# Residual bias of the last group on TensorE, its copies on ScalarE, and the seventh group's counts added by TensorE

### Which function is being tuned?

```python
x_ctx = qdgat(x)                                   # four rounds
h  = x_ctx + out_proj(mha(x_ctx))                  # 16 heads of 8
x1 = layernorm(h, ln1_g, ln1_b)
gp = softmax(x1 @ w_group + b_group)               # 4 groups, the largest is taken
ep = softmax(x1 @ w_expert[g] + b_expert[g])       # 2 experts in it, the larger is taken
e  = 2 * argmax(gp) + argmax(ep[g])
y  = relu(x1 @ w1[e] + b1[e]) @ w2[e] + b2[e]
out = x + layernorm(x1 + max(gp) * max(ep[g]) * y, ln2_g, ln2_b)
```

### What was edited?

Thirteen fillers are put into the first four steps of attention on TensorE. The residual of the last group's four batches gets its bias by a matmul before the wait for the heads, and ScalarE copies the sum. The last three links of the seventh group's routing, which add its counts for the last group, are left out; `rank` of the last group adds the seventh group's choices itself, from a second buffer of `oh_h`. The sums over the first 13 tiles (`first_taken`) go from VectorE to GpSimd, behind the steps, and the operations of the first table are spread over steps 26 to 29. In `scatter` and in the sends the increment of `passed` goes to another wait.

```diff
-        oh_h = sb("oh_h", [128, GB, EXPERTS], BF16)
+        oh_h = sb("oh_h", [128, 2, GB, EXPERTS], BF16)
+        GAPS = {-1: 5, 0: 2, 1: 3, 2: 3}
+            def taken_ends():
+                pool.wait_ge(S("table_ready"), 2)
...
+                pool.tensor_scalar(t_base[:, :], C("tile")[:, 0:LATER], taken[:, 0:1], float(N), ALU.add, ALU.mult)\
+                    .then_inc(S("taken_chain"), 1)
             def rest(k):
                 if k == 1:
+                    taken_ends()
                     norm1_power(G - 1)
...
-                    pool.wait_ge(S(f"in_tile{t % RING}"), turn_of(t, RING))
-                    pool.wait_ge(S("fin_ready"), t + 1).then_inc(S("passed"), 1)
+                    pool.wait_ge(S(f"in_tile{t % RING}"), turn_of(t, RING)).then_inc(S("passed"), 1)
+                    pool.wait_ge(S("fin_ready"), t + 1)
...
             def residual(v):
+                last = v >= B - GB
+                if last:
+                    pe.matmul(HB, C("ident")[:, 0:1].broadcast_to([128, N]),
+                              rowv[:, RCOLS["bo"][0]:RCOLS["bog"][1]], start=True, stop=False)
+                    pe.matmul(HB, ctx_t[:, v * N:(v + 1) * N], cst[:, 0:D + LOGITS], start=False, stop=False)
                 pe.wait_ge(S("ot_ready"), v + 1)
...
             def rank(p, counted):
+                hot = oh_h[:, p % 2, :, :]
+                older = range(GB) if p == G - 1 else ()
...
+                    for b in older:
+                        pe.matmul(Y1[:, GT // 2:GT // 2 + EXPERTS], ones_h[:, :], oh_h[:, 1 - p % 2, b, :],
+                                  start=False, stop=False)
...
+            def fill(u):
+                room = HB if u < GB else Y0
+                for _ in range(GAPS.get(u, 0)):
+                    pe.matmul(room[:, 0:D], C("before"), C("ones"), start=True, stop=True)
...
+                if u == -1:
+                    pe.wait_ge(msg_evac, STEPS + 1)
+                fill(u)
                 if batch(u + LEAD):
                     pe.wait_ge(S("tops_ready"), 2 * (u + LEAD) + 1)
...
-                    pe.wait_ge(S("route_chain"), (G - 2) * ROUTE + SUM_LINK)
+                    pe.wait_ge(S("route_chain"), chain(G - 2, RANK_LINK))
                     rank(G - 1, True)
...
-                if u == B - 3:
-                    first_taken()
...
+                if u == B - GB - 2:
+                    first_full(0)
                 if u == B - GB - 1:
-                    first_full()
-                    first_ends()
-                if u == B - GB:
-                    first_rows()
+                    first_full(2)
+                if u == B - GB + 1:
+                    tile_ends(FIRST)
+                    tile_rows(0, FIRST)
...
-                    route(G - 2, range(SLOT_LINK, ROUTE))
...
+            def residual_out(v):
+                if v == B - GB:
+                    act.wait_ge(S("lgr_ready"), G - 2)
+                act.wait_ge(S("h_mm"), v + 1)
+                act.activation(h_s[:, (G - 1) % 2, v % GB, :], HB, ACT.Copy).then_inc(S("h_ready"), 1)
...
+                if u == B:
+                    residual_out(B - GB)
             def rest(k):
                 if k == 0:
+                    residual_out(B - 3)
                     heads_turned(B - 2)
                 if k == 1:
                     heads_turned(B - 1)
+                    residual_out(B - 2)
+                    residual_out(B - 1)
                     norm1_out(G - 2)
```

More of the change, by code:

```diff
@@ L404, in build, with chain @@
         ROUTE = 21
+        def chain(p, n):
+            return p * ROUTE + n if p < G - 1 else (G - 2) * ROUTE + SLOT_LINK + n
         HOT_LINK, DIFF_LINK, RANK_LINK, SLOT_LINK, SUM_LINK = 11, 12, 13, 18, 21
@@ L697, in scatter @@
                 if b == 0:
-                    pool.wait_ge(S("route_chain"), p * ROUTE + SLOT_LINK)
-                    pool.wait_ge(S("row_x1"), p + 1).then_inc(S("passed"), 1)
-                pool.wait_ge(S("row_ids"), p * GB + b + 1)
+                    pool.wait_ge(S("row_ids"), p * GB + 1)
+                    if p == G - 1:
+                        pool.wait_ge(S("row_x1"), p + 1).then_inc(S("passed"), 1)
+                        pool.wait_ge(S("route_chain"), chain(p, SLOT_LINK))
+                    else:
+                        pool.wait_ge(S("route_chain"), chain(p, SLOT_LINK)).then_inc(S("passed"), 1)
+                        pool.wait_ge(S("row_x1"), p + 1)
+                else:
+                    pool.wait_ge(S("row_ids"), p * GB + b + 1)
                 pool.indirect_dma_start(sorted_rows, bass.IndirectOffsetOnAxis(ap=slot_i[:, p % 2, b:b + 1], axis=0),
@@ L772, in _ @@
                     scatter(norm - 1, 3)
+            def taken_ends():
+                pool.wait_ge(S("table_ready"), 2)
+                pool.memset(upto_first[:, 0:1], 0.0).then_inc(S("taken_chain"), 1)
+                pool.memset(taken[:, EXPERTS:EXPERTS + 1], 0.0).then_inc(S("taken_chain"), 1)
+                pool.tensor_scalar(upto_first[:, 1:EXPERTS + 1], cum[:, :], float(FIRST), None, ALU.min)\
+                    .then_inc(S("taken_chain"), 1)
+                pool.wait_ge(S("taken_chain"), 3)
+                pool.tensor_tensor(taken[:, 0:EXPERTS], upto_first[:, 1:EXPERTS + 1], upto_first[:, 0:EXPERTS],
+                                   ALU.subtract).then_inc(S("taken_chain"), 1)
+                pool.wait_ge(S("taken_chain"), 4)
+                pool.tensor_tensor(turn[:, :], taken[:, 1:EXPERTS + 1], taken[:, 0:EXPERTS], ALU.subtract)\
+                    .then_inc(S("taken_chain"), 1)
+                pool.wait_ge(S("taken_chain"), 5)
+                pool.tensor_scalar(turn[:, :], turn[:, :], float(N), float(REGION), ALU.mult, ALU.add)\
+                    .then_inc(S("taken_chain"), 1)
+                pool.tensor_scalar(t_base[:, :], C("tile")[:, 0:LATER], taken[:, 0:1], float(N), ALU.add, ALU.mult)\
+                    .then_inc(S("taken_chain"), 1)
             def rest(k):
                 if k == 1:
+                    taken_ends()
                     norm1_power(G - 1)
@@ L1155, in residual @@
             def residual(v):
-                g, b = divmod(v, GB)
+                last = v >= B - GB
[3 more added lines that the diff above has]
+                    pe.matmul(HB, ctx_t[:, v * N:(v + 1) * N], cst[:, 0:D + LOGITS], start=False, stop=False)
                 pe.wait_ge(S("ot_ready"), v + 1)
-                pe.matmul(HB, ctx_t[:, v * N:(v + 1) * N], cst[:, 0:D + LOGITS], start=True, stop=False)
+                if not last:
+                    pe.matmul(HB, ctx_t[:, v * N:(v + 1) * N], cst[:, 0:D + LOGITS], start=True, stop=False)
                 pe.matmul(HB, o_t[:, v % 2, :], W("wo", 0, D + LOGITS), start=False, stop=True).then_inc(S("h_mm"), 1)
@@ L1174, in rank @@
             def rank(p, counted):
-                pe.wait_ge(S("route_chain"), p * ROUTE + HOT_LINK)
+                pe.wait_ge(S("route_chain"), chain(p, HOT_LINK))
+                hot = oh_h[:, p % 2, :, :]
+                older = range(GB) if p == G - 1 else ()
                 if counted:
                     for b in range(GB):
-                        pe.matmul(Y1[:, GT // 2:GT // 2 + EXPERTS], ones_h[:, :], oh_h[:, b, :], start=(b == 0), stop=False)
+                        pe.matmul(Y1[:, GT // 2:GT // 2 + EXPERTS], ones_h[:, :], hot[:, b, :], start=(b == 0), stop=False)
+                    for b in older:
+                        pe.matmul(Y1[:, GT // 2:GT // 2 + EXPERTS], ones_h[:, :], oh_h[:, 1 - p % 2, b, :],
+                                  start=False, stop=False)
                     pe.matmul(Y1[:, GT // 2:GT // 2 + EXPERTS], ones_h[:, :], cs_h[:, :], start=False, stop=True)
-                pe.matmul(Y1[:, 0:GB * EXPERTS], before_h[:, :], oh_h[:, :, :].rearrange("p b e -> p (b e)"),
+                pe.matmul(Y1[:, 0:GB * EXPERTS], before_h[:, :], hot.rearrange("p b e -> p (b e)"),
                           start=True, stop=False)
+                for b in older:
+                    pe.matmul(Y1[:, 0:GB * EXPERTS].rearrange("p (b e) -> p b e", b=GB), ones_h[:, :],
+                              oh_h[:, 1 - p % 2, b, :].unsqueeze(1).broadcast_to([128, GB, EXPERTS]),
+                              start=False, stop=False)
                 for b in range(GB - 1):
@@ L1186, in rank @@
                     pe.matmul(Y1[:, (b + 1) * EXPERTS:GB * EXPERTS].rearrange("p (b e) -> p b e", b=later),
-                              ones_h[:, :], oh_h[:, b, :].unsqueeze(1).broadcast_to([128, later, EXPERTS]),
+                              ones_h[:, :], hot[:, b, :].unsqueeze(1).broadcast_to([128, later, EXPERTS]),
                               start=False, stop=False)
@@ L1685, in route @@
                 per_batch = lambda ap, n: ap.unsqueeze(1).broadcast_to([128, GB, n])
+                hot = oh_h[:, p % 2, :, :]
                 for n in links:
                     if n > 0:
-                        dve.wait_ge(S("route_chain"), p * ROUTE + n)
```

(43 more changed lines are left out.)

### What did one profiled run look like?

One profiled execution on the slowest core, in us unless ns is written; L12 is line 12 of the kernel. 1 busy time (PEld: TensorE's weight loads), 2 busy tenths in 40 slices (PEclk: granted clock), 3 DMA queues, 4 the chain that ended last, 5 costly groups with the idle time before them and its releaser, 6 DMA issues. The chain is left out here.

```text
span 531.3 us, 14967 instructions
## 1 busy us (share of the span) xinstructions
PE 482.1 (91%) x4945; PEld 331.7 (62%) x4945; DVE 425.7 (80%) x1190; ACT 380.8 (72%) x1151; POOL 272.5 (51%) x462
## 2 busy tenths in 40 slices
PE   5998889999999999999978999999999878789990
PEld 3765556667776767766534565656565545689990
DVE  2489988888888888999864568888888887898992
ACT  3567688888887888777844767768687754678990
POOL 0485763332222223303623445678788756577774
PEclk9999999999999999999998999999999998989996
DMA  8800799999999200040420000001104113525530
GB/s 345 336 1 2 230 296 300 290 295 283 307 297 301 69 0 0 22 138 1 163 76 2 3 1 2 12 23 51 43 33 182 41 51 100 144 86 146 150 108 10
DMA packets 49955, 65.65 MB, mean 124 GB/s; under 512 B 2509, under 2 KB 45522, under 8 KB 48736
## 3 DMA queue, kind: packets, MB, share of 16 engines
q1 hardware_dynamic: 47104, 58.42, 37.7%
q0 software_dynamic: 2784, 6.37, 3.4%
HBM read 21.04 MB, written 44.19 MB: 123 GB/s over the span
## 5 line engine op out<-in xcount | busy, mean ns | idle before, releaser
L1605 DVE TENSOR_REDUCE nm<-SC 128x8 f32<-128x1024 f32 x64 | 75.4, 1219 | 30.1 <-PE SC L1099 29.4
L2120 ACT ACTIVATE room_p<-ST 128x512 f32<-128x512 f32 (+1 forms) x96 | 64.1, 739 | 37.5 <-PE ST L1118 37.5
L1501 DVE TENSOR_REDUCE room_w<-SC 128x512 f32<-128x2048 f32 x32 | 73.0, 2281 | 1.0 <-PE SC L928 1.0
L600 POOL TENSOR_TENSOR spread<-parts,units 128x48 bf16<-128x48 bf16 x32 | 8.8, 275 | 124.5 <-DVE parts L1476 124.5
L2027 ACT ACTIVATE room_w<-room_w,shift 128x128 f32<-128x128 f32 x128 | 49.7, 390 | 19.4 <-DVE shift L1510 19.4
L2018 ACT ACTIVATE room_w<-ST,cv 128x128 f32<-128x128 f32 x128 | 36.4, 365 | 18.4 <-PE ST L943 18.4
L795 POOL DMA_INDIRECT out<-room_v x39 | 38.2, 981 | 12.5 <-issue 8.2
L701 POOL DMA_INDIRECT sorted_rows<-room_w,slot_i x32 | 33.4, 1042 | 17.7 <-issue 9.3
L943 PEld LDWEIGHTS ST<-room_w 128*128 128x128 f32 x256 | 33.1, 191 | 14.2 <-issue 13.0
L1112 PE MATMUL ST<-room_v,room_w 32*128 32x512 f32 x256 | 37.3, 651 | 4.8 <-DVE room_w L1629 1.9
L2036 ACT ACTIVATE room_w<-room_w,inv 128x128 f32<-128x128 f32 x128 | 41.0, 407 | 0.1
(11 more groups left out here) (302 smaller groups left out, 1330.7 us busy)
## 6 DMA issues: line engine op xcount, KB each, us to landing
sorted_rows<-w SPq DMA_DIRECT2D x8, 4290.0 KB, 38.2
room_v<-sorted_rows SPq DMA_DIRECT2D x39, 130.0 KB
x_t<-xT SPq DMA_DIRECT2D x2, 1024.0 KB, 8.3
ctx_t<-adj SPq DMA_DIRECT2D x1, 2048.0 KB, 16.9
biased_rows<-room_w SPq DMA_DIRECT2D x2, 1024.0 KB, 4.3
room_w<-biased_rows SPq DMA_DIRECT2D x8, 256.0 KB
room_w<-mask SPq DMA_DIRECT2D x1, 1536.0 KB, 19.8
w<-weights SPq DMA_DIRECT2D x1, 1356.0 KB, 8.9
```

The source lines that it names most:

```text
L1501: dve.tensor_reduce(logit[:, :, :], SC[:, :, :].rearrange("p b (i m) -> p b m i", i=TYPES), AX_X, ALU.max)\
L1605: dve.tensor_reduce(nm[:, v % 2, 2 * PER_R * pair:2 * PER_R * (pair + 1)], SC[:, 2 * pair:2 * pair + 2, :].rearrange("p r (i n) -> p (r i) ...
L2120: act.activation(ex[:, v % 2, first:last, :], ST[:, first:last, :], ACT.Exp)\
```

### How fast was the old version?

| what | value |
|---|---|
| measured, median of three | 533.03 us |
| the profiled execution, its time and its span | 533.24 us, 531.3 us |
| TensorE, VectorE, ScalarE, GpSimd busy | 91%, 80%, 72%, 51% |
| granted clock over 270 to 285 us (start of attention) | 0.89, TensorE busy 11.20 of 15 us |
| over 415 to 425, 425 to 435, 435 to 445 us | 1.00 each, TensorE busy 8.63, 7.87, 6.85 of 10 us |
| over 445 to 455, 455 to 465, 465 to 475 us | 0.83, 1.00, 0.83; VectorE busy 6.12, 8.87, 9.28 of 10 us |
| over 500 to 515 us (tile loop) | 1.00, TensorE busy 15.00 of 15 us |

### What did the forecast say?

The prediction took TensorE's clock and VectorE at the hand-over to set the pace where the change acts. Gains of 1.4 + 1.5 + 0.7 + 1.2 = 4.8 us, less 0.3 for new matmuls, gave 528.5 us, between 525.2 and 531.6.

### Did it help?

Run time stayed within half a per cent, down by 0.46%.

| what | before | after |
|---|---|---|
| measured, median of six each, in turn | 533.23 us (532.96 to 535.21) | 530.29 us (529.48 to 531.79) |
| ratio to the kernel before | | 0.9954, 95% interval 0.9932 to 0.9976 |
| profiled execution: time, span | 533.24, 531.3 us | 530.27, 528.4 us |

The change is faster by 2.9 us at the medians; 4.5 us were forecast.

A forecast was written before the change was run, and what follows sets the result against it.

The forecast's parts named there:

- The fillers: Start of attention: filling two 1.30 us gaps keeps TensorE's clock up; about 1.6 us are lost there, 1.4 expected back.
- The hand-over: Attention to expert tiles: early sums move from VectorE to GpSimd, the early table takes their place; 1 to 2 us back.
- 0.7 us of clock: Hand-over to the tiles: part of the 1.7 us lost to TensorE's lower clock (0.83 over 445 to 455 us) returns.
- Copies and counting operations: VectorE until 470 us: four 0.29 us copies go to ScalarE, three sums (0.6 us) become matmuls; about 1 us shows.
- The forecast's way to the other side: ScalarE's copies delay seventh group's norm and expert activations about 1.5 us each, late table delays tile loads; 535 us, slower 0.08.
- The 0.3 us taken off for the new matmuls: TensorE: the cost of the added small matmuls, subtracted from the summed gain of 4.8 us.
- the tiles end earlier by what their start gains: Expert tiles, behind VectorE's result: TensorE is full there, so an earlier start carries through to the end.

### Why was the forecast right in its direction and too large?

**The main cause.** The change gained 2.9 us and not 4.5 because the early table's new place sets two small operations of VectorE behind two long ones of GpSimd (a multiplication and an addition on 128x512 for a norm, about 1.28 us each), and behind them stands VectorE's copy that TensorE waits for. With those two held back until the table was done, TensorE's wait there fell from 3.11 to 0.59 us and the changed kernel took 528.05 us, a ratio of 0.9891 (0.9873 to 0.9910) to the kernel before, instead of 0.9954 (0.9932 to 0.9976) and, measured again, 0.9946 (0.9928 to 0.9965): the meeting costs 0.0055 to 0.0063 of 533 us, about 3 us. The table's new places, tried with the moved sums alone, shortened two steps of attention by 2.2 us, lost more than half of that one step later and the rest by the first tile, and gave 0.9999. Of the parts tried alone, only the fillers at the start of attention gained: added to the kernel before, they gave 0.9973 (0.9951 to 0.9995), about 1.4 us of 533. So what held the gain down is shown; what makes it up is shown in part only (see what stays open).

**The fillers, forecast at 1.4 us: right in size by itself, not in its reason.** The forecast took the fall of the clock after two gaps of 1.30 us as a fixed cost. Four kernels without the fillers were profiled; the kernel before shows the fall (0.89 over 270 to 285 us), the other three do not (1.00), among them the change without its fillers, with the same gap of 1.30 us. Two of the other three have the same two gaps of 1.30 us. So the forecast took one execution's loss for the median's, and that the median moved by about as much is in part luck. The kernel before ranged from 530.76 to 536.54 us in 29 executions, with the fillers alone from 530.98 to 532.83 us in 12; but the change without its fillers was as narrow, 529.95 to 531.58 us in 6.

**The hand-over, forecast at 1.5 us and 0.7 us of clock: this step failed.** It counted the operations moved away and took eight small ones at 0.2 to 0.3 us for what came in their place. It did not ask what GpSimd does at that moment. Two of the table's operations on 13 columns, `t_row` and `exp_i`, took 1.62 and 1.24 us, against 0.17 us each with GpSimd held back. TensorE's wait before the last step of scores grew from 1.92 to 3.11 us instead of shrinking, and the clock fell to 0.80 and 0.86 over 435 to 445 and 445 to 455 us. The row of 1.86 us in the old trace, a 26-column operation that the forecast read as costly in itself, has the same look: it ended at 444.41 us, when GpSimd's operation of 443.08 us had just ended, and two other operations of its kind on 26 columns took 0.20 and 0.17 us in that trace. So the kernel before very likely had the same meeting, and the change traded one operation caught in it for two; that one was not tried by itself.

The Trainium skill, "SBUF — State Buffer", section "Who interferes with whom", says that a VectorE operation with two inputs in SBUF contends with a GpSimd operation that reads SBUF, that `tensor_scalar` can enter a two-port mode that does so too, and that whichever starts first keeps the shared ports for its whole duration. The traces agree that the two contend: 1.62 us against 0.17 us for the same `tensor_tensor`. For `exp_i` they agree on the order as well, since GpSimd's operation starts at 440.22 us, `exp_i` at 440.30, and both end together. For `t_row` they don't: it starts at 438.56 us, 0.30 us before GpSimd's operation, and still ends with it. The profile's spans on GpSimd are rough, so which came first there is not shown. A `tensor_tensor` with two inputs on 128x104 at 437.97 us, while GpSimd issued a scatter, took 0.27 us.

**Copies and counting operations, forecast at 1.2 us (about 1 us in the forecast's own working, less what the copies take back): next to nothing.** With the four copies back on VectorE the change measured 0.9946 (0.9930 to 0.9962), with the three counting operations back 0.9931 (0.9906 to 0.9955); neither lost anything that shows. Leaving the counting operations out of the kernel before gave 0.9990 (0.9973 to 1.0006). For the copies the traces show one reason: ScalarE makes the last of them, at 455.49 us, ahead of the seventh group's norm, which began at 455.68 us (455.63 us before the change) though TensorE led by 1.6 us. With the copies back on VectorE the norm began 1.68 us behind the first tile's transpose instead of 3.31 us. The forecast's way to the other side, a hold-up of about 1.5 us by ScalarE's copies, was right there; it cost no time that shows. The 0.3 us taken off for the new matmuls was not measured by itself.

**What stays open.** The parts tried alone give 0.9973, 0.9999 and 0.9990, together about 0.996; the whole gave 0.9954 and, measured again, 0.9946. The rest, under 1 us, lies within the intervals and may belong to the copies or to the order of the waits in GpSimd's scatter and sends, which were not tried on the kernel before. The change without its fillers measured 0.9952 (0.9936 to 0.9968), no worse than with them, which fits poorly with 0.9973 for the fillers alone, though the intervals, 0.9 to 1.2 us to either side, don't rule out a loss of 1.4 us; how often the clock falls at the start in each kernel would settle it, and single profiles can't. What is on record for every execution is the granted clock over its whole span. Its mean is 0.981 in 56 executions of the kernel before and 0.987 in 18 of the changed kernel, 0.986 in 6 of the change without its fillers, 0.984 in 12 with the fillers alone, 0.983 in 12 with the counting operations left out alone, and 0.978 in 12 with the table's places and sums alone. So the whole change spares time at the lower clock, with its fillers or without them, and none of the parts tried alone spares as much.

**Where the next lead went.** With GpSimd held back, the first tile started 4.4 us earlier than in the changed kernel, and not all of it arrived: VectorE then waited 2.33 us for the last group's rows from memory, TensorE waited 3.15 us behind it, and the clock fell there instead (0.79 over 465 to 475 us). That was the longest of its four executions (529.35 us), so the loss need not be in each. The forecast had the tiles end earlier by what their start gains, since TensorE is full there. But GpSimd's 39 sends of the finished rows, 0.97 us and a gap of mostly 0.30 us each, are packed as densely: from the first to the end of the last they took 50.45 us in the kernel before, 50.09 us after the change and 52.48 us in this execution, where ten in the first half came at 1.45 us or more instead of 1.28. Its first send was 3.31 us earlier than in the changed kernel, its last ended only 0.92 us earlier.

### What carries over to other kernels?

When small VectorE operations are moved, look at what GpSimd runs in the new place: an operation of 0.17 us can take 1.6 us there, and a single wait that puts GpSimd second may be worth more than the move (0.9891 against 0.9954 here). Time an engine's operation in two places of the trace before taking a long one for costly. A fall of TensorE's clock in one trace need not come in every execution (here in one profile of four): compare the range of many executions, and try each part of a change alone.

### What was not expected of the hardware?

- VectorE's additions on 128x13 elements took 1.62 us while GpSimd worked on 128x512, and 0.17 us with GpSimd held back; `scalar_tensor_tensor` on 128x4 with two inputs took 1.07 us beside GpSimd's second operation, and 0.16 us in the changed kernel, where it came after it.
- Behind the same 1.30 us gap the eight matmuls took 1.96 us in one execution and 1.14 us in another: the clock went to its lower level in one and stayed in the other.
